# Reordering the two batches that close a Gelu phase: which of batch 7's steps stand ahead of batch 6's routing

### Which function is being tuned?

```python
h = gelu(x @ fi_w + fi_b) @ fo_w + fo_b + x            # layer_sum
s = (h - mean(h)) * rsqrt(var(h) + 1e-5) * fo_g + fo_be # layer_moments, s_root
x = x0 + tanh(g_xattn) * s                             # base, gated_sum
y = layernorm(x)                                       # sum_moments, y_root
h = rms_weight * y * rsqrt(mean(y * y) + 1e-6)         # hidden
scores = softmax(h @ gate_w.T)
top_w, top_i = top_k(scores, 2)                        # route_to_picks
# every token goes to its two experts; each expert reads its own list of tokens
out = sum over experts of share * (silu(h @ w1.T) * (h @ w3.T)) @ w2.T
x = x + tanh(g_ffn) * (y + out)
```

### What does the change do?

GpSimd adds batch 7's bias row (`base(7)`) at the end of period 7, ahead of batch 5's scatter, instead of in period 8. Batch 5's scatter is cut in two: six of its eight indirect transfers stay in period 7, and the other two follow batch 7's first root (`s_root_of(7)`) in period 8. On VectorE, in period 8 alone, `gated_sum(7)` and `sum_moments(7)` stand ahead of `route_to_picks(6)`, and `hidden(7)` ahead of `route_to_slots(6)`. The same instructions are issued; no buffer or size differs.

```diff
--- before.py
+++ after.py
@@ -68,6 +68,7 @@
 
 POOL_LO, DVE_LO = (3, 4), (0, 1, 2, 5, 6, 7)
 ROUTE_STEPS = 24
+LATE_PICK = 6
 UPS, LAG = 3, 4
 DX = D + 3
 GAP, FIRST, ROW = D, D + 1, D + 2
@@ -1261,7 +1262,7 @@
                                y_var[:, :, :].rearrange("p n q -> p (n q)"), neg_half[:, :],
                                ALU.pow).then_inc(y_root, 1)
 
-        def scatter(b):
+        def begin_scatter(b):
             k = b % 2
             if b >= 2:
                 pool.wait_ge(scattered[k], scatters(b - 2))
@@ -1270,7 +1271,10 @@
             pool.wait_ge(row_made, b + 1)
             pool.wait_ge(A["expert_start"]["cleared"], 16 * (2 + NE * (b + 1)))
             pool.wait_ge(slots_made, b + 1)
-            for n in range(2 * QT):
+
+        def scatter(b, picks_now):
+            k = b % 2
+            for n in picks_now:
                 pool.indirect_dma_start(
                     out=scratch["xs"], in_=hn_tok[:, k, n % QT], in_offset=None,
                     out_offset=bass.IndirectOffsetOnAxis(ap=slot_now[:, k, n:n + 1], axis=0)) \
@@ -1298,10 +1302,12 @@
             for s in range(KF):
                 if gelu and s == 1:
                     residual(i)
-                if first and s == 2:
+                if 1 <= i < B and s == 2:
                     base(i - 1)
                 if first and s == 3:
                     s_root_of(i - 1)
+                if i == B and s == 3:
+                    scatter(B - 3, range(LATE_PICK, 2 * QT))
                 if gelu and s in POOL_LO:
                     pool.wait_ge(in_hi_made, i * KF + s + 1)
                     pool.tensor_tensor(in_lo[:, s % 4], gelu_out[:, s % 4],
@@ -1309,8 +1315,11 @@
                         .then_inc(lo_pool, 1)
                 if first and s == 6:
                     y_root_of(i - 1)
+                if i == B - 1 and s == 7:
+                    base(B - 1)
                 if second and s == 7:
-                    scatter(i - 2)
+                    begin_scatter(i - 2)
+                    scatter(i - 2, range(LATE_PICK if i == B - 1 else 2 * QT))
                 if i == 0 and s == 5:
                     A["last_finish"](pool)
 
@@ -1549,7 +1558,7 @@
                 if s == 3 and first:
                     layer_moments(i - 1)
                 if s == 4:
-                    if second:
+                    if second and i != B:
                         begun[0] = route_to_picks(i - 2)
                     if first:
                         gated_sum(i - 1)
@@ -1557,12 +1566,16 @@
                         low_in(i + 1, 0)
                 if s == 5 and first:
                     sum_moments(i - 1)
+                if s == 5 and i == B:
+                    begun[0] = route_to_picks(B - 2)
                 if s == 6:
+                    if i == B:
+                        hidden(B - 1)
                     if second:
                         route_to_slots(i - 2, begun[0])
                     if following:
                         low_in(i + 1, 1)
-                    if first:
+                    if 1 <= i < B:
                         hidden(i - 1)
                 if gelu and s in DVE_LO:
                     low_slice(i, s)
```

### What did one profiled run look like?

The page is one execution under the profiler, slowest core; times in us unless marked ns, Lnnn a source line. Parts: engine busy times, 40 slices in busy tenths (PEclk is TensorE's granted clock), DMA queues, the critical chain, the costliest instruction groups (busy, mean ns, idle before and its releaser), DMA issues. The chain is left out here.

```text
span 1816.1 us, 35174 instructions
## 1 busy us (share of the span) xinstructions
PE 1686.6 (93%) x11784; PEld 1212.9 (67%) x11784; DVE 1438.1 (79%) x2828; ACT 1208.2 (67%) x2256; POOL 1152.2 (63%) x1052
## 2 busy tenths in 40 slices
PE   3999999999999999999989989829999999999996
PEld 2445454455544455554448888828999999999996
DVE  6888898889889888888826898976777777877873
ACT  2477777777777777777756545416777777777773
POOL 4357556675655855555457556555777778777776
PEclk8799999999999999999989999958999999999998
DMA  7645655556655556655318575646677777777772
GB/s 197 131 104 115 134 126 123 123 119 120 132 127 132 116 119 121 121 131 113 93 39 303 191 268 191 247 138 225 214 243 223 234 227 218 247 218 232 236 231 54
DMA packets 122921, 303.04 MB, mean 167 GB/s; under 512 B 24794, under 2 KB 44890, under 8 KB 122484
## 3 DMA queue, kind: packets, MB, share of 16 engines
q1 hardware_dynamic: 107860, 279.97, 54.6%
q0 software_dynamic: 13440, 17.93, 5.0%
q10 hardware_dynamic: 1440, 2.89, 0.6%
HBM read 198.46 MB, written 102.01 MB: 165 GB/s over the span
## 5 line engine op out<-in xcount | busy, mean ns | idle before, releaser
L799 DVE TENSOR_REDUCE nz<-ps 128x1 f32<-128x512 f32 x1024 | 642.7, 681 | 94.4 <-PE ps L1004 93.2
L740 ACT ACTIVATE spare<-ps 128x512 f32<-128x512 f32 x1024 | 544.2, 608 | 138.0 <-PE ps L1015 137.2
L1004 PE MATMUL ps<-kq 50*128 50x512 f32 x1024 | 382.7, 463 | 16.0 <-DMA kq<-parts_kept 13.3
L2038 POOL TENSOR_TENSOR kq<-slices_f,kq 128x256 fp32r<-128x256 f32 x224 | 294.0, 1407 | 116.0 <-ACT kq L2096 116.0
L1015 PE MATMUL ps<-kq 52*128 52x512 f32 x1024 | 360.7, 444 | 2.1 <-ACT spare L740 2.1
L1015 PEld LDWEIGHTS ps<-kq 52*128 52x128 f32 x1024 | 166.6, 187 | 269.6 <-issue 121.4
L1027 PE MATMUL ps<-spare,vaug 128*32 128x512 f32 x2048 | 276.8, 613 | 0.0
L1004 PEld LDWEIGHTS ps<-kq 50*128 50x128 f32 x1024 | 172.8, 190 | 45.7 <-DVE nz L799 24.6
L1947 DVE TENSOR_TENSOR slices_f<-ps_f,slices_f 128x256 f32<-128x256 f32 x224 | 94.1, 420 | 119.0 <-ACT slices_f L2088 100.0
L2195 PE MATMUL ps_f<-kq 128*128 128x256 f32 x896 | 179.8, 284 | 2.5 <-DVE kq L1910 2.5
L532 POOL CAST nsplit<-nzt 128x128 fp32r<-128x128 f32 x64 | 18.6, 291 | 234.5 <-DVE nzt L809 234.5
(11 more groups left out here) (266 smaller groups left out, 4046.8 us busy)
## 6 DMA issues: line engine op xcount, KB each, us to landing
we_raw<-in_experts_w SPq DMA_DIRECT2D x120, 896.0 KB, 5.0
kq<-parts_kept SPq DMA_DIRECT2D x384, 128.0 KB, 4.4
xs<-zeros SPq DMA_DIRECT2D x64, 518.0 KB, 7.8
parts_kept<-parts SPq DMA_DIRECT2D x64, 512.0 KB, 3.2
x_raw<-xs SPq DMA_DIRECT2D x32, 259.0 KB, 2.8
x<-sum_tok SPq DMA_DIRECT2D x16, 512.0 KB, 2.9
x_tok<-x SPq DMA_DIRECT2D x16, 512.0 KB, 5.0
x_tok<-in_x SPq DMA_DIRECT2D x8, 512.0 KB, 4.7
```

The source lines that it names most:

```text
L740: act.activation(probs[:, e % 8], ps[:, bank_of[e, u][0]], ACT.Exp, scale=SCALE).then_inc(exp_made, 1)
L799: dve.tensor_reduce(nz[:, g % 2, place:place + 1], ps[:, max_bank(u, m)], AX.X, ALU.max, negate=True).then_inc(max_made, 1)
L1004: pe.matmul(ps[:, max_bank(u, m)], qst[block, u % 2, pair, qt * P:(qt + 1) * P], kst[block, u % 2, pair, :], start=True, stop=True).then_i ...
L2038: pool.tensor_tensor(u_lo[:, it], u_f[:, pq % UPS], u_hi[:, it].bitcast(F32), ALU.subtract).then_inc(ulo_made, 1)
```

### How long did it take before?

| | |
|---|---|
| median of 3 runs | 1814.32 us (1811.0 to 1814.42) |
| profiled execution | 1817.78 us, its span 1816.1 us |
| busy share of the span | PE 93%, DVE 79%, ACT 67%, POOL 63% |
| granted TensorE clock, mean | 0.964 of full speed |
| batch 7's rows turned by TensorE | starts at 1201.12 us |
| last indirect transfer of batch 7 issued | 1222.82 us |
| first matrix product of the expert loop | 1231.35 us |

### What did the forecast say?

The prediction took VectorE to set the end of the Gelu part, up to TensorE's turn of batch 7's rows. Its terms, -2.6 + 0.4 + 1.6, gave -0.6 us; it forecast 1813.4 us, 8 times in 10 between 1810.4 and 1815.8.

### Did it help?

Change in run time: +0.27%.

The changed kernel took 1820.1 us, median of 7 runs (1815.97 to 1823.64), against 1814.42 us for the kernel before beside it (7 runs, 1811.0 to 1819.88). The ratio is 1.0027, 95% interval 1.0014 to 1.004: 0.27% slower, which is 4.9 us, with 2.5 to 7.3 us as the interval. The forecast was 1813.4 us and no measurable change.

What follows compares the result with a forecast made beforehand.

Steps and rivals of the forecast that it cites:

- The step that failed: VectorE, period 8: putting batch 7's rows before batch 6's slots saves nothing before the turn and costs some 0.4 us.
- The slower case: Period 7's tail: bias row holds up VectorE, late transfers delay batch 7's second root, about 1816 us; chance of slower 0.10.
- The gain of 2.6 us: VectorE, centring and scaling batch 7's sum: four instructions fall from 4.20 to about 1.6 us without the bias row beside.
- The cost of the collision: End of period 7: moved bias row meets VectorE writing batch 6's rows, costing 1.5 to 2 us, counted as 1.6 lost.
- 0.4 us for the small coefficient instructions: VectorE, period 8: small coefficient instructions behind batch 7's rows now stand ahead of batch 6's slots, costing some 0.4 us.
- its sum: Path to the turn of batch 7's rows: -2.6 + 0.4 + 1.6 = -0.6 us; -2.2 us if the collision is mostly absorbed.

### Why was the prediction wrong?

**The main cause.** The change delays two of batch 5's eight indirect transfers to about 1190.2 and 1191.6 us, and there the 16 DMA engines are wholly busy with a store and the last of the zero rows that SyncE writes to the same array (DMA share 1.00 from 1188.5 to 1197.5 us). The last one took 7.86 us to land. VectorE reuses batch 5's row buffer for batch 7's rows, so it stood still for 3.2 us until 1199.5, and since the change also put batch 6's slots behind those rows, TensorE's turn of batch 7's rows slid to 1203.47 us. From the last point that the change leaves alone (the start of GpSimd's second root in period 7) to that turn is 29.15 us, 3.06 us more than before; this is the stretch that the figures below speak of. With the zero rows issued one period earlier and nothing else altered, the same transfer landed in 2.7 us, the stretch was 0.27 us shorter than before, and the time was level with it (ratio 0.9994, 0.998 to 1.0009). With the slots put back ahead of the rows the transfer still took 7.2 us, but the stretch was 0.15 us shorter than before (ratio 0.9998, 0.9983 to 1.0012).

**The step that failed.** The prediction said that swapping batch 7's rows and batch 6's slots "saves nothing there, and costs some 0.4 us". It left out that the rows wait for batch 5's scatter. Before the change that wait was met long before it was asked. Timeline and transfer issue of the kernel before:

```profile
1187.35 0.96 POOL L1274 DMA_INDIRECT xs<-spare,slot_now  x1 [0.30 <-issue]
...
1199.68 1.38 DVE L1453 TENSOR_SCALAR spare<-gx_tok,g_mv,y_rstd 128x256 f32<-128x256 f32 x4
```

```profile
xs<-spare,slot_now POOLq DMA_INDIRECT x1, 6.1
```

The last transfer had landed by 1193.5 us, and the rows started at 1199.68. The change moved both ends towards each other, the landing to 1199.4 and VectorE's readiness to about 1196.3. A slack of 6.2 us became a wait of 3.2, and it was in no term of the sum. Counted from the unchanged point, the 9.4 us between the two are 4.9 us by which the last transfer was issued later, 1.8 us by which it took longer (6.1 us before, also beside zero rows), and 2.7 us by which VectorE was ready sooner.

**The slower case named the late transfers, with the wrong mechanism.** The strongest way to a slower kernel that the prediction saw had the two late transfers delay batch 7's second root. They did not: that root started at 1194.02 us, 3.8 us earlier than before, and GpSimd had sat idle 1.32 us ahead of it. Issuing a transfer costs GpSimd about 1.3 us; what was dear was its landing.

**The gain of 2.6 us came.** The prediction took it from the four instructions that centre and scale batch 7's sum. They took 1.6 us instead of 4.20 once GpSimd's bias row no longer ran beside them.

**The cost of the collision was 1.87 us, not 1.6.** The prediction expected the moved bias row to hold up VectorE's four instructions for batch 6's rows. It fell one instruction earlier, on a cast of eight numbers a partition: 2.04 us instead of 0.17. With the bias row moved alone, the stretch was 0.78 us shorter (2.6 gained, 1.87 lost) and the kernel faster, ratio 0.9985 (0.9972 to 0.9998). The prediction's 0.4 us for the small coefficient instructions behind the rows came as forecast: in the changed kernel they hold VectorE for 0.4 us between batch 7's rows and batch 6's slots.

The Trainium skill, page "SBUF — State Buffer", section "SBUF: two separate sides", says that GpSimd and those VectorE instructions that run in a two-port mode or read two inputs from the on-chip memory take one pair of ports in turn: whichever starts first has it for its whole instruction, while the other is fully blocked. The trace is in line with it for the cast, whose 2.04 us end as the 2.41 us bias row does. The reduction ahead of the cast began 0.15 us after the bias row and was not held up, at 0.22 us.

**The range was too narrow, but that is not what made the miss.** The forecast lies 6.7 us below the 1820.1 us measured: 5.7 us of that is the distance of the two medians taken side by side, and 0.9 us the gain that the forecast counted on (its sum gives 0.6 us, the other 0.3 are not worked out in it). The range rested on three runs of the kernel before that spread over 3.4 us. In 35 later runs the same kernel spread over 12 us with a median of 1817.17, 26 of them above the range's upper end of 1815.8, and the point at which the change begins moved between 1173.5 and 1181.0 us over six profiles.

**What stays open.** For the whole change the ratio comes to 4.9 us (2.5 to 7.3) and the stretch shows 3.06. The interval holds it, and the expert loop behind was not longer in the profile of the changed kernel. With the bias row moved alone the ratio comes to 2.7 us faster (0.4 to 5.1) and the stretch shows 0.78. Whether the differences are more than noise was not settled.

### What carries over to other kernels?

When a change moves an instruction forward and a transfer back, list every wait of the moved instruction with its slack, the ones of buffer reuse above all: a wait that never showed in the chain may be the next limit. Price a transfer by what the DMA engines do from its issue on, not by its usual time to landing. And put work that is ready (here the slots) ahead of the instruction that may wait, not behind it.

### What did the runs show of the hardware?

An indirect transfer of 128 rows issued by GpSimd landed in 2.7 us where the DMA engines had a share of 0.22 over the nine us around it, and in 7.86 us where they had 1.00, among SyncE's writes of 259 KB each.

The Trainium skill, page "DMA: Bandwidth & Descriptors", section "Queues, rings and completion order", says that each DMA engine takes turns between the queues it has work for, a whole packet at a time. This trace does not show such turns for the late transfer: it was issued at 1191.55 us, but from 1195 to 1196 us SyncE's queue moved 160 packets and GpSimd's none, and only as SyncE's ran out, from 1196 to 1197 us, were there 30 of GpSimd's beside 69 of SyncE's. Whether the transfer's packets were ready to be taken before that is not shown.

A VectorE cast of 128x8 numbers took 2.04 us beside a GpSimd addition of 128x1024 and 0.17 us alone: how small an instruction is does not shield it. A reduction to 128x8 beside the same addition took 0.22 us, as it did in the kernel before with no GpSimd instruction running.
